# Mixture-of-experts tail: when the closing sum's loads start, and which engine issues them

## The chip, the cores and the metric

The kernel runs on one core of a Trainium2 chip. A core has TensorE (PE, matmuls), VectorE (DVE, elementwise work and reductions), ScalarE (ACT, activations, and a queue that issues DMAs), GpSimd (POOL, elementwise work and indirect DMAs), SyncE (SP, which only issues DMAs and waits), and 16 DMA engines that serve the queues of all of them. The metric is the device time of one execution in microseconds (us), less is better. A profile is one execution with its own time; its span runs from the first instruction to the last.

## What is computed

The input `x` has 16 sequences of 128 tokens with 256 channels: 2048 rows. Two blocks follow one another, each added to its input:

```python
x = x + attn(cond(x, W, A, Bm, scalings, itok_B_0_6), Wq, bq, Wk, bk, Wv, bv, Wo, bo)
x = x + ffn(cond2(x, itok_B_0_15, W, b), router_weight, ..., down_proj_bias)

# ffn: 16 experts, each token goes to 4 of them
logits = x @ router_weight.T + router_bias
top_val, top_idx = jax.lax.top_k(logits, 4)
top_val = jax.nn.softmax(top_val, axis=-1)
gate_up = einsum('th,ehd->etd', x, gate_up_proj) + gate_up_proj_bias
gate, up = min(gate_up[..., ::2], 7), clip(gate_up[..., 1::2], -7, 7)
out = einsum('etd,edh->eth', (up + 1) * gate * sigmoid(1.702 * gate), down_proj) + down_proj_bias
out = (out * router_scores.T[:, :, None]).sum(axis=0)
```

`cond` is a linear layer with a low-rank adapter chosen by sequence, `attn` causal attention with 16 heads, `cond2` a linear layer whose weights are chosen by sequence. All of it is float32.

## The kernel before

Attention runs first, a loop over the 16 sequences that takes about half of the span. Its result for a sequence (`x1`) is stored as that sequence's rows of the output `out`. The router's choice for each token gives it four places in `x_sorted`, a buffer in HBM that is grouped by expert; GpSimd scatters the rows there, each with its token's number and its gates.

**Tiles.** The experts' work goes by tiles of 128 rows of one expert. The number of tiles, `NT`, is fixed at 79: 2048 x 4 / 128 = 64, and up to 15 more because each expert's rows are rounded up to whole tiles. With these inputs the router sends 472, 516, 517, 554, 548, 559, 544, 420, 616, 425, 412, 700, 381, 427, 504 and 597 rows to the 16 experts; rounded up to tiles of 128 each, that is 4, 5, 5, 5, 5, 5, 5, 4, 5, 4, 4, 6, 3, 4, 4 and 5 tiles: 73. So tiles 0 to 72 hold rows, and the last six, 73 to 78, are spare: they are computed like the others, from a tile of zeros, and their rows are added to 128 padding rows behind the 2048 real ones. The compiled program doesn't know the 73; which tile belongs to which expert is worked out at run time by VectorE in two plans. The first (`PLAN1`) covers the 32 early tiles, from the counts of the first 12 sequences. The second (`PLAN2`) runs in small steps between the tiles 11 to 20: `late_counts`, `tiles_of` (rows to tiles), `late_running_count` (`cum`, the running sum of tiles over the experts, less what the early tiles took), `experts_past` and so on to `in_range`; at `ROW_AT + 2`, tile 20, the plan is copied to one row (`plan`, kept in the tile `BT`), from which the engines read it into registers.

**One tile.** SyncE loads its rows from `x_sorted` (`load_one`, 16 buffers, so tile t waits for the add of tile t - 16). TensorE transposes (L655), multiplies with the expert's gate and up weights (L662), transposes again (L673) and multiplies with the down weights (L704). VectorE adds biases, clips and gates (L1132 to L1159) and writes the tile's result to `yb`, one of four buffers (`y_out`, L1148), for which the add of the tile four before must have landed. GpSimd then adds these rows to HBM with an indirect DMA (`add`, L482): even tiles go to `out`, odd ones to `more_rows`, an internal buffer that was set to zero. Adds to the same one of these two accumulators go one at a time: each waits for the landing of the one before, counted by `s_added[0]` (`out`) and `s_added[1]` (`more_rows`), 16 for each landing.

**Closing sum.** When all adds have landed, `out[row] + more_rows[row]` is formed for the 2048 rows: five stages (`STAGE_ROWS`, rows per partition), each loading its part of both accumulators into `We`, where the weights of the first six experts were, summing on VectorE (L1402) and storing back to `out`. SyncE waits for all 40 adds of the even tiles and then loads the parts of `out` (L428). ScalarE waits for all 39 adds of the odd tiles, issues the loads of `more_rows` (L969), and then, stage by stage, waits for the sum and stores it (L972). The order on each engine is that of the code; nothing reorders it.

```python
sp.wait_ge(s_added[0], 16 * ((NT + 1) // 2))
for n in range(STAGES):
    sp.dma_start(stage[n][0], stage_rows(out, n)).then_inc(s_sum_in[n], 16)
...
act.wait_ge(s_added[1], 16 * (NT // 2))
for n in range(STAGES):
    act.dma_start(stage[n][1], stage_rows(more_rows, n)).then_inc(s_sum_in[n], 16)
```

Of the kernel before, what the change touches and what calls it, by code (L numbers as in the profile page):

```python
# [6 lines left out]
I32 = mybir.dt.int32  # L7
U32 = mybir.dt.uint32
ALU = mybir.AluOpType
# [15 lines left out]
E = 16  # L25
# [5 lines left out]
NT = ROWS * TOPK // 128 + E - 1  # L31
# [9 lines left out]
PLAN_COLS = 96  # L41
# [4 lines left out]
PADROWS = 128  # L46
ACCS = 2
OWN = ROWS // 128
STAGE_ROWS = (4, 4, 4, 2, 2)
STAGES = len(STAGE_ROWS)  # L50
STAGE_FIRST = tuple(sum(STAGE_ROWS[:n]) for n in range(STAGES))

# [1 line left out]
def adaln_attn_moe(nc: bass.Bass, a, out):  # L54

    ctx = ExitStack()
    with ctx:
# [6 lines left out]
        def sem(name):  # L64
            return ctx.enter_context(nc.semaphore(name))
# [43 lines left out]
        BT = sb("BT", [RANK, H + 1])  # L109
# [50 lines left out]
        t_r = sb("t_r", [128, 1])  # L160
        tile_of = sb("tile_of", [128, 2])

        plan = BT[0:1, 0:2 * PLAN_COLS + E].bitcast(I32)
        plan_rows = plan[:, 0:2 * PLAN_COLS].rearrange("o (w t) -> o w t", w=2)
        first_pad = plan[:, 2 * PLAN_COLS:2 * PLAN_COLS + E]
        Wa = We[:, (E - HELD) * WE:(E - HELD) * WE + ADS * C * H]
        xa = oT[0:RANK, 0, :]
        lora_A = We[:, 0:H]
# [59 lines left out]
        s_passed = sem("waits_passed")  # L228
        s_plan = sem("plan_steps")
        s_planrow = sem("plan_on_one_row")  # L230
        s_first_pad = sem("first_pad_rows_known")
        s_pads = sem("pad_rows_behind_experts_stored")
        s_loaded = [sem(f"tile_loaded{i}") for i in range(RING)]
# [13 lines left out]
        def stand_alone(eng, *waits):  # L247


            for s, v in waits:  # L250
                wait(eng, s, v)
            eng.sem_inc(s_passed, 1)
# [38 lines left out]
        def stage_rows(r, n):  # L291

            return r[0:ROWS].rearrange("(p b) h -> p (b h)", b=OWN)[:, STAGE_FIRST[n] * H:(STAGE_FIRST[n] + STAGE_ROWS[n]) * H]

# [8 lines left out]
        def _(sp):  # L303
# [119 lines left out]
            for k in range(EARLY // GROUP + (NT // GROUP - EARLY // GROUP) // 2 * 2, NT // GROUP + 1):  # L423
                load(k, k % 2, k // 2)

            sp.wait_ge(s_added[0], 16 * ((NT + 1) // 2))
            for n in range(STAGES):
                sp.dma_start(stage[n][0], stage_rows(out, n)).then_inc(s_sum_in[n], 16)  # L428


        @block.gpsimd
# [409 lines left out]
        def _(act):  # L841
# [122 lines left out]
            act.activation(scratch[:], small[:, 0:1], ACT.Sigmoid)  # L964
            steps(act, GATES_AT, NT + 1, GATES_AT, NT - 3, tstep)

            act.wait_ge(s_added[1], 16 * (NT // 2))
            for n in range(STAGES):
                act.dma_start(stage[n][1], stage_rows(more_rows, n)).then_inc(s_sum_in[n], 16)  # L969
            for n in range(STAGES):  # L970
                act.wait_ge(s_sum_done, n + 1)
                act.dma_start(stage_rows(out, n), stage[n][0]).then_inc(s_sum_out, 16)  # L972
# [4 lines left out]
        def _(dve):  # L977
# [189 lines left out]
            def then(m):  # L1167
                m.then_inc(s_plan, 1)
                n[0] += 1

            def so_far():
                dve.wait_ge(s_plan, n[0])
# [51 lines left out]
            def late_running_count():  # L1224
                running_count()
                so_far()
                then(dve.tensor_tensor(out=cum[:], in0=cum[:], in1=early_left[:], op=ALU.subtract))

            def late_hops():
                so_far()  # L1230
# [120 lines left out]
            for t in range(4, STATIC):  # L1351
                u = t % RING
                if t % GROUP == 0:
                    e = experts_of(mybir.EngineType.DVE, t // GROUP)
                if t == RANK_AT + 2:
                    wait(dve, f["y_ready"], RANK_AT + 1)
                    ranked(B - 1, YB[u % 2][:, H:H + E])
                if t == COUNTS_AT + 2:
                    wait(dve, f["y_ready"], COUNTS_AT + 1)
                    late_counts(u % 2)  # L1360
                if t == ROW_AT + 2:
                    assert n[0] == PLAN2_TILES
                    wait(dve, f["y_ready"], ROW_AT + 1)
                    wait(dve, s_planrow, 2)
                    then(dve.tensor_copy(plan_rows[:, :, PLAN_AT + EARLY:PLAN_AT + EARLY + LATE_COLS],
                                         YB[u % 2][0:1, H:H + 2 * LATE_COLS].rearrange("o (w t) -> o w t", w=2)))
                    assert n[0] == PLAN2
                tstep(t, u, t // RING, lambda back, u=t % GROUP: e(u - back))
                if t == 4:
                    place_slots(B - 2, 0)  # L1370
                if t == 5:
                    place_gates(B - 2, 0)
                if t == 6:
                    choose(B - 1)
                if t == 7:
                    choose_mask(B - 1)
                if t == 8:
                    left_of_early()
                if t == RANK_AT + 3:
                    place_slots(B - 1, 1)  # L1380
                if t == RANK_AT + 4:
                    place_gates(B - 1, 1)
                if t == COUNTS_AT + 3:
                    tiles_of()
                if t == COUNTS_AT + 4:
                    late_running_count()
                if t == COUNTS_AT + 5:
                    experts_past()
                    late_hops()
                if t == COUNTS_AT + 6:  # L1390
                    pick_expert()
                    skip(hop)
                if t == COUNTS_AT + 7:
                    skipped()
                    late_tile()
                if t == COUNTS_AT + 8:
                    in_range()
            tile_steps(dve, mybir.EngineType.DVE, STATIC // GROUP, (NT - 1) // GROUP, NT + 2, tstep)

            for n in range(STAGES):  # L1400
# [87 lines left out]
```

## Time and profile before

| | us |
|---|---|
| median of 3 runs | 538.26 (536.62 to 538.7) |
| the profiled execution | 537.75 |
| its span | 535.9 |
| TensorE busy | 491.2 (92%) |
| VectorE busy | 411.0 (77%) |
| ScalarE busy | 251.9 (47%) |
| GpSimd busy | 260.7 (49%) |

The page also has the span in 40 equal slices of 13.4 us. TensorE is busy for nine tenths or more in nearly all of them, one tenth in the last but one and none in the last; the DMA engines move 166 and then 343 GB/s in these two, after 48 to 97 in the six before. Granted clock is 0.971 over the span. The chain of work that ended last is followed back from the last instruction: at each step to what released it. In the rows below, L428 and the like are lines of the kernel before, a bracket behind an instruction tells how long its engine was idle before it and what ended that, and SPq, ACTq are the queues from which SyncE and ScalarE issue DMAs.

### The profile page before, as it was taken

Reading aid. Unit: us, or ns where it says so; the run is one execution under the profiler, and the core shown is the slowest. Engines: PE = TensorE matmul, PEld = TensorE weight load, DVE = VectorE, ACT = ScalarE, POOL = GpSimd, SP = SyncE. Lnnn points to the kernel's source line nnn. Section 1 sums busy time; section 2 is a strip of 40 time slices with the busy share of each in tenths; the row PEclk is TensorE's granted clock in tenths of the full one; section 3 lists DMA queues with packets and bytes.
Section 4 is the critical chain, followed back from the end, with each engine's and each line's share of the span. In section 5 each row is a group of like instructions: output and inputs, shape, how many; then the busy total and the mean of one; then the engine's idle time right before and its main releaser. Section 6 shows DMA issues by size and latency. Waiting matters only on the chain.

```text
span 535.9 us, 11275 instructions
## 1 busy us (share of the span) xinstructions
PE 491.2 (92%) x2676; PEld 326.5 (61%) x2677; DVE 411.0 (77%) x1133; ACT 251.9 (47%) x820; POOL 260.7 (49%) x196
## 2 busy tenths in 40 slices
PE   8799999999999999999799999999999999999910
PEld 4567677766676777665466555666666566666510
DVE  3677777878877778798479988888888878888813
ACT  1466667666666676666434433333333333333300
POOL 0233655544666555445317665555555454555530
PEclk9899999999999999999799999999999999999975
DMA  6944545556654555227636589645555655644378
GB/s 213 356 155 158 151 153 186 167 190 208 208 196 144 162 180 180 91 93 262 220 96 112 104 178 194 103 87 97 83 86 95 98 84 85 97 62 48 40 166 343
DMA packets 50801, 79.47 MB, mean 148 GB/s; under 512 B 6450, under 2 KB 37570, under 8 KB 50498
## 3 DMA queue, kind: packets, MB, share of 16 engines
q1 hardware_dynamic: 34882, 55.60, 33.6%
q0 software_dynamic: 14448, 19.31, 21.2%
q10 hardware_dynamic: 1440, 4.19, 2.0%
q8 instruction: 13, 0.21, 0.2%
q14 instruction: 18, 0.15, 0.1%
HBM read 49.29 MB, written 28.23 MB: 145 GB/s over the span
## 4 chain that ended last, share of the span: by engine, by line
PE 65%; DVE 16%; issue 6%; DMA 5%; ACT 5%; DVEq 1%; POOL 0%; SPq 0%; ACTq 0%; POOLq 0%
PE bank L662 21%; PE bank L704 10%; PE bank L602 6%; PE bank L620 5%; ACT P L858 4%; PE bank L637 4%; PE bank L627 3%; PE bank L655 3%; PE bank L673 3%; PE bank L535 2%; DVE nmax L997 2%; DVE P L992 2%; DVE rsum L1005 2%; PE bank L609 2%; DMA We<-out_rows 1%
## 5 line engine op out<-in xcount | busy, mean ns | idle before, releaser
L662 PE MATMUL bank<-We,xT 128*128 x316 | 149.7, 595 | 0.0
L449 POOL TENSOR_TENSOR kM<-kT,small 128x1024 f32<-128x1024 f32 x32 | 60.0, 1896 | 113.0 <-ACT kT L871 100.9
L858 ACT ACTIVATE P<-P,nmax 128x128 f32<-128x128 f32 x256 | 92.1, 394 | 43.5 <-DVE nmax L997 39.6
L704 PE MATMUL bank<-We,PT 128*128 x316 | 82.3, 383 | 2.0 <-ACT PT L895 1.8
L662 PEld LDWEIGHTS bank<-We,xT 128*128 128x128 f32 x316 | 54.2, 192 | 37.2 <-issue 37.2
L454 POOL DMA_INDIRECT x_sorted<-x,slot_row x64 | 63.3, 990 | 23.9 <-issue 16.6
L885 ACT ACTIVATE xT<-bank 128x256 f32<-128x256 f32 x79 | 30.3, 384 | 91.6 <-PE bank L655 90.1
L620 PE MATMUL bank<-kM,qT 128*128 128x512 f32 x128 | 64.1, 605 | 0.0
L704 PEld LDWEIGHTS bank<-We,PT 128*128 128x128 f32 x316 | 54.0, 190 | 8.8 <-issue 4.5
L865 ACT ACTIVATE PT<-bank 128x512 f32<-128x512 f32 x64 | 37.9, 592 | 29.9 <-PE bank L627 29.1
L637 PE MATMUL bank<-PT,vpad 128*32 128x128 f32 x512 | 41.2, 283 | 6.0 <-ACT PT L865 6.0
L997 DVE TENSOR_REDUCE nmax<-P 128x4 f32<-128x512 f32 x64 | 43.8, 684 | 1.7
L992 DVE TENSOR_TENSOR P<-bank,patterns 128x512 f32<-128x512 f32 x64 | 43.5, 679 | 0.6 <-PE bank L620 0.5
L1132 DVE TENSOR_TENSOR WT<-bank,be 128x512 f32<-128x512 f32 x40 | 27.7, 692 | 19.4 <-PE bank L662 17.2
L627 PE MATMUL bank<-small,P 128*128 128x128 f32 x256 | 40.1, 280 | 0.6 <-ACT P L858 0.6
L637 PEld LDWEIGHTS bank<-PT,vpad 128*32 128x32 f32 x512 | 23.6, 110 | 24.9 <-ACT PT L865 21.5
L627 PEld LDWEIGHTS bank<-small,P 128*128 128x128 f32 x256 | 30.0, 143 | 6.7 <-issue 3.6
L1023 DVE COPY oT<-bank 64x128 f32<-64x128 f32 x64 | 18.2, 285 | 20.6 <-PE bank L637 20.0
L1132 DVE TENSOR_TENSOR WvT<-bank,be 128x512 f32<-128x512 f32 x39 | 26.9, 691 | 8.7 <-PE bank L662 8.7
L890 ACT ACTIVATE PT<-WT 128x256 f32<-128x256 f32 x40 | 16.7, 416 | 35.6 <-DVE WT L1137 35.5
L482 POOL DMA_INDIRECT out_rows<-WqT,kM x10 | 16.2, 1620 | 29.7 <-DVE WqT L1148 27.2
L895 ACT ACTIVATE PT<-bank 128x256 f32<-128x256 f32 x79 | 29.0, 367 | 3.0 <-PE bank L673 3.0
(164 smaller groups left out, 882.8 us busy)
## 6 DMA issues: line engine op xcount, KB each, us to landing
We<-in_experts SPq DMA_DIRECT2D x16, 768.0 KB, 6.0
be<-in_expert_biases SPq DMA_DIRECT2D x16, 384.0 KB, 7.7
kM<-x_sorted SPq DMA_DIRECT2D x35, 136.5 KB, 2.8
P<-x_sorted SPq DMA_DIRECT2D x35, 136.5 KB, 2.6
W<-in_W SPq DMA_DIRECT2D x16, 256.0 KB
x_sorted<-in_pad_tile SPq DMA_DIRECT2D x17, 136.5 KB, 5.0
more_rows<-xb SPq DMA_DIRECT2D x1, 2176.0 KB, 9.7
xT<-in_xT SPq DMA_DIRECT2D x16, 128.0 KB
```

The lines of the kernel that those rows point to most:

```text
L449: pool.tensor_tensor(out=kM[:, c], in0=kT[:, c, :].unsqueeze(1).broadcast_to([128, CH, S]), in1=kmask[:].unsqueeze(2).broadcast_to([128, C ...
L454: pool.indirect_dma_start(out=x_sorted, out_offset=bass.IndirectOffsetOnAxis(ap=slot_row[bp][:, j:j + 1], axis=0), in_=x2[bp][:], in_offse ...
L620: pe.matmul(SC[g][:], qT[:, c, :], kM[:, c, n:n + GH, :].rearrange("p e t -> p (e t)"), start=True, stop=True).then_inc(z["scores_ready"], 1)
L627: m = pe.transpose(PB[g % 2][:, n * S:(n + 1) * S], P[:, g, n, :], ident[:])
L637: m = pe.matmul(PB[g % 2][at_row:at_row + 2 * HD, 0:S], v, PT[g % 2][:, n, :], start=(n % 2 == 0), stop=(n % 2 == 1))
L662: return pe.matmul(GU[par][:], xgT[par][:, c * 128:(c + 1) * 128], We[:, bass.ds(e * WE + c * 2 * D, 2 * D)], start=(c == 0), stop=(c == C ...
L704: m = pe.matmul(YB[par][:, 0:H], hhT[par][:, c * 128:(c + 1) * 128], We[:, bass.ds(e * WE + (C * 2 * D + c * H), H)], start=(c == 0), stop ...
L858: m = act.activation(P[:, g, n, :], P[:, g, n, :], ACT.Exp, bias=nmax[:, g, n:n + 1], accum_out=summed)
L865: act.activation(PT[g % 2][:].rearrange("q h t -> q (h t)"), PB[g % 2][:], ACT.Copy)\
L992: dve.tensor_tensor(out=P[:, g], in0=SC[g][:].rearrange("q (h t) -> q h t", h=GH), in1=causal.rearrange("q (h t) -> q h t", h=GH), op=ALU. ...
L997: dve.tensor_reduce(out=nmax[:, g], in_=P[:, g], axis=AX.X, op=ALU.max, negate=True).then_inc(z["max_done"], 1)
L1132: dve.tensor_tensor(out=g2, in0=GU[par][:], in1=be[:, bass.ds(e * BE, 2 * D)], op=ALU.add)\
```

## The change

The wait ahead of the closing sum's loads now asks only for the landings of those tiles that hold rows. VectorE computes their number for each accumulator from `cum` in the second plan: with T tiles, (T + 1) // 2 even and T // 2 odd ones, times 16 (`half_count`, `rows_landed`, four more columns of `plan`). SyncE reads both into a register and waits for them; then it issues all ten loads, in turns from `out` and `more_rows`. ScalarE issues only the stores. SyncE's waits for all adds come after the loads. The stages are of 2, 4, 4, 4 and 2 rows instead of 4, 4, 4, 2 and 2. The sums on VectorE stay behind the work of the last tile in its order.

```diff
--- before.py
+++ after.py
@@ -46,7 +46,7 @@
 PADROWS = 128
 ACCS = 2
 OWN = ROWS // 128
-STAGE_ROWS = (4, 4, 4, 2, 2)
+STAGE_ROWS = (2, 4, 4, 4, 2)
 STAGES = len(STAGE_ROWS)
 STAGE_FIRST = tuple(sum(STAGE_ROWS[:n]) for n in range(STAGES))
 
@@ -160,9 +160,11 @@
         t_r = sb("t_r", [128, 1])
         tile_of = sb("tile_of", [128, 2])
 
-        plan = BT[0:1, 0:2 * PLAN_COLS + E].bitcast(I32)
+        plan = BT[0:1, 0:2 * PLAN_COLS + E + 2 * ACCS].bitcast(I32)
         plan_rows = plan[:, 0:2 * PLAN_COLS].rearrange("o (w t) -> o w t", w=2)
         first_pad = plan[:, 2 * PLAN_COLS:2 * PLAN_COLS + E]
+        half_count = plan[:, 2 * PLAN_COLS + E:2 * PLAN_COLS + E + ACCS]
+        rows_landed = plan[:, 2 * PLAN_COLS + E + ACCS:2 * PLAN_COLS + E + 2 * ACCS]
         Wa = We[:, (E - HELD) * WE:(E - HELD) * WE + ADS * C * H]
         xa = oT[0:RANK, 0, :]
         lora_A = We[:, 0:H]
@@ -228,6 +230,7 @@
         s_passed = sem("waits_passed")
         s_plan = sem("plan_steps")
         s_planrow = sem("plan_on_one_row")
+        s_rows_landed = sem("landings_of_tiles_with_rows_known")
         s_first_pad = sem("first_pad_rows_known")
         s_pads = sem("pad_rows_behind_experts_stored")
         s_loaded = [sem(f"tile_loaded{i}") for i in range(RING)]
@@ -423,9 +426,15 @@
             for k in range(EARLY // GROUP + (NT // GROUP - EARLY // GROUP) // 2 * 2, NT // GROUP + 1):
                 load(k, k % 2, k // 2)
 
+            sp.wait_ge(s_rows_landed, 4)
+            for w in range(ACCS):
+                covering = sp.value_load(rows_landed[0:1, w:w + 1], min_val=16, max_val=(NT + 1 - w) // 2 * 16)
+                stand_alone(sp, (s_added[w], covering))
+            for n in range(STAGES):
+                for w in range(ACCS):
+                    sp.dma_start(stage[n][w], stage_rows((out, more_rows)[w], n)).then_inc(s_sum_in[n], 16)
             sp.wait_ge(s_added[0], 16 * ((NT + 1) // 2))
-            for n in range(STAGES):
-                sp.dma_start(stage[n][0], stage_rows(out, n)).then_inc(s_sum_in[n], 16)
+            sp.wait_ge(s_added[1], 16 * (NT // 2))
 
 
         @block.gpsimd
@@ -964,9 +973,6 @@
             act.activation(scratch[:], small[:, 0:1], ACT.Sigmoid)
             steps(act, GATES_AT, NT + 1, GATES_AT, NT - 3, tstep)
 
-            act.wait_ge(s_added[1], 16 * (NT // 2))
-            for n in range(STAGES):
-                act.dma_start(stage[n][1], stage_rows(more_rows, n)).then_inc(s_sum_in[n], 16)
             for n in range(STAGES):
                 act.wait_ge(s_sum_done, n + 1)
                 act.dma_start(stage_rows(out, n), stage[n][0]).then_inc(s_sum_out, 16)
@@ -1224,7 +1230,18 @@
             def late_running_count():
                 running_count()
                 so_far()
+                for w in range(ACCS):
+                    dve.tensor_scalar(out=half_count[:, w:w + 1], in0=cum[0:1, E - 1:E], scalar1=float(1 - w), scalar2=None, op0=ALU.add)\
+                        .then_inc(s_rows_landed, 1)
+                dve.wait_ge(s_rows_landed, 2)
                 then(dve.tensor_tensor(out=cum[:], in0=cum[:], in1=early_left[:], op=ALU.subtract))
+
+            def landings_with_rows():
+
+                dve.tensor_scalar(out=half_count, in0=half_count, scalar1=1, scalar2=None, op0=ALU.arith_shift_right)\
+                    .then_inc(s_rows_landed, 1)
+                dve.wait_ge(s_rows_landed, 3)
+                dve.tensor_scalar(out=rows_landed, in0=half_count, scalar1=16.0, scalar2=None, op0=ALU.mult).then_inc(s_rows_landed, 1)
 
             def late_hops():
                 so_far()
@@ -1395,6 +1412,8 @@
                     late_tile()
                 if t == COUNTS_AT + 8:
                     in_range()
+                if t == COUNTS_AT + 9:
+                    landings_with_rows()
             tile_steps(dve, mybir.EngineType.DVE, STATIC // GROUP, (NT - 1) // GROUP, NT + 2, tstep)
 
             for n in range(STAGES):
```

The two places where instructions move, and one where some are added, as the programs have them. SyncE at the end of its program; before, from the last load of a tile's rows on (`P` is one of the buffers of rows, `We` holds the stages, `ISA` is a wait or register instruction):

```order
L361 ISA [waits rows_added0]
L361 DMA P<-x_sorted 128x273
L428 DMA We<-out_rows 128x1024 [waits rows_added0]
L428 DMA We<-out_rows 128x1024 x2
L428 DMA We<-out_rows 128x512 x2
L57 UNCONDITIONAL_BRANCH
```

Here each accumulator's loads stand behind the wait for all of its adds. SyncE at the same place now, from the last load of a tile's rows on, without the end, which has loads in the same turns down to 128x512 and then a branch that waits for `rows_added1` and `rows_added0`:

```order
L364 DMA P<-x_sorted 128x273
L431 TENSOR_LOAD BT [waits landings_of_tiles_with_rows_known]
L431 ISA x2
L431 TENSOR_LOAD BT [waits rows_added0]
L431 ISA x2
L435 DMA We<-out_rows 128x512 [waits rows_added1]
L435 DMA We<-more_rows 128x512
L435 DMA We<-out_rows 128x1024
L435 DMA We<-more_rows 128x1024
L435 DMA We<-out_rows 128x1024
L435 DMA We<-more_rows 128x1024
L435 DMA We<-out_rows 128x1024
```

All ten loads stand behind two register loads (`BT` holds the plan) and the waits for counts; the waits for all adds stand behind the loads.

ScalarE at the end of its program, before, from the last two activations of the tiles on:

```order
L895 ACTIVATE PT<-bank 128x256 [waits y_ready,hhT_ready] x2
L969 DMA We<-more_rows 128x1024 [waits rows_added1]
L969 DMA We<-more_rows 128x1024 x2
L969 DMA We<-more_rows 128x512 x2
L972 DMA out_rows<-We 128x1024 [waits sums_done] x3
L972 DMA out_rows<-We 128x512 [waits sums_done] x2
L57 UNCONDITIONAL_BRANCH [waits sums_stored]
```

The loads of `more_rows` wait here for all odd tiles, ahead of the stores. ScalarE at the same place now:

```order
L904 ACTIVATE PT<-bank 128x256 [waits y_ready,hhT_ready] x2
L978 DMA out_rows<-We 128x512 [waits sums_done]
L978 DMA out_rows<-We 128x1024 [waits sums_done] x3
L978 DMA out_rows<-We 128x512 [waits sums_done]
L57 UNCONDITIONAL_BRANCH [waits sums_stored]
```

Its five loads are gone, and the stores follow the tiles' work directly.

VectorE after the work of tile 14, before (`cum` is the running count; the last rows belong to tile 15):

```order
L1159 SCALAR_TENSOR_TENSOR W_0<-WT,PT 128x256 [waits hhT_ready,uclip_done,glu_done]
L1182 SCALAR_TENSOR_TENSOR cum<-one_e,ntilef 128x16 [waits plan_steps]
L1227 TENSOR_TENSOR cum<-cum,early_left 128x16 [waits plan_steps]
L1132 ISA [waits hh_done,gu_ready]
L1132 TENSOR_TENSOR WvT<-bank,be 128x512
L1137 TENSOR_SCALAR WvT<-WvT 128x256 [waits gub_done]
```

The subtraction follows the running count directly. VectorE at the same place now:

```order
L1165 SCALAR_TENSOR_TENSOR W_0<-WT,PT 128x256 [waits hhT_ready,uclip_done,glu_done]
L1188 SCALAR_TENSOR_TENSOR cum<-one_e,ntilef 128x16 [waits plan_steps]
L1234 TENSOR_SCALAR BT<-cum 1x1 [waits plan_steps]
L1234 TENSOR_SCALAR BT<-cum 1x1
L1237 TENSOR_TENSOR cum<-cum,early_left 128x16 [waits landings_of_tiles_with_rows_known]
L1138 ISA [waits hh_done,gu_ready]
L1138 TENSOR_TENSOR WvT<-bank,be 128x512
L1143 TENSOR_SCALAR WvT<-WvT 128x256 [waits gub_done]
```

Two instructions of one element each, into the plan, have come between the running count and the subtraction, and the subtraction waits for them. Two more, of two elements, stand after tile 19, ahead of the copy of the plan.

## Rows read from the trace of the kernel before

**Rows 1.** Part 4 of the page: the chain that ended last, by engine.

```profile
PE 65%; DVE 16%; issue 6%; DMA 5%; ACT 5%; DVEq 1%; POOL 0%; SPq 0%; ACTq 0%; POOLq 0%
```

**Rows 2.** The chain from 480 us on, in order: start us, us, what.

```profile
513.76 0.03 POOLq L252
513.79 0.52 issue
514.32 0.22 POOLq L57
514.54 5.94 DMA out_rows<-WoT,P
520.48 0.02 issue
...
521.38 7.86 DMA We<-out_rows
```

**Rows 3.** Instructions from 490 us on, in order: start us, us, what [idle before].

```profile
498.17 1.64 POOL L482 DMA_INDIRECT out_rows<-WqT,P  x1 [1.50 <-DVE WqT L1148]
...
504.88 1.55 POOL L482 DMA_INDIRECT out_rows<-WoT,P  x1 [2.24 <-issue]
...
512.77 0.48 DVE L1148 SCALAR_TENSOR_TENSOR WoT<-be,P,bank 128x256 f32<-128x256 f32 x1 [1.55 <-PE bank L704]
514.54 1.55 POOL L482 DMA_INDIRECT out_rows<-WoT,P  x1 [0.95 <-DMA out_rows<-WqT,P]
515.82 2.82 ACTq L969 DMA_DIRECT2D We<-more_rows  x5
520.50 2.42 SPq L428 DMA_DIRECT2D We<-out_rows  x5
526.65 5.04 DVE L1402 TENSOR_TENSOR We<-We 128x1024 f32<-128x1024 f32 x5 [13.40 <-DMA We<-out_rows]
527.91 4.90 ACTq L972 DMA_DIRECT2D out_rows<-We  x5
```

**Rows 4.** Busy time by 2 us; the last two columns: DMA share, GB/s.

```profile
512.00:514.00 2.00, 0.51 (x3) 0.11 (x1) 0.48 (x1) 0.00 (x0) 1.55 (x1) 1.00 0.63 70
...
518.00:520.00 2.00, 0.00 (x0) 0.00 (x0) 0.00 (x0) 0.00 (x0) 0.00 (x0) 0.50 0.98 312
520.00:522.00 2.00, 0.00 (x0) 0.00 (x0) 0.00 (x0) 0.00 (x0) 0.00 (x0) 0.50 1.03 408
...
532.00:534.00 2.00, 0.00 (x0) 0.00 (x0) 0.00 (x0) 0.00 (x0) 0.00 (x0) 0.50 0.98 389
534.00:536.00 2.00, 0.00 (x0) 0.00 (x0) 0.00 (x0) 0.00 (x0) 0.00 (x0) 0.50 0.14 51
```

**Rows 5.** DMA issues between 497 and 499 us; the last number: us to landing.

```profile
out_rows<-WqT,P POOLq DMA_INDIRECT x1, 3.9
```

**Rows 6.** GpSimd's DMA queue, 490 to 536 us: packets, MB, share of 16 engines.

```profile
q0 software_dynamic: 1440, 1.31, 25.5%
```

**Rows 7.** DMA queues from 520.5 to 521 us; q10 is ScalarE's.

```profile
q10 hardware_dynamic: 61, 0.20, 100.6%
```

**Rows 8.** DMA queues from 518.5 to 519 us; q0 is GpSimd's.

```profile
q10 hardware_dynamic: 31, 0.13, 71.9%
q0 software_dynamic: 25, 0.02, 28.8%
```

**Rows 9.** DMA queues from 518 to 518.5 us.

```profile
q10 hardware_dynamic: 20, 0.08, 51.1%
q0 software_dynamic: 20, 0.02, 39.2%
```

**Rows 10.** Instructions of VectorE after tile 14's work.

```profile
316.15 0.18 DVE L1182 TENSOR_TENSOR_SCAN cum<-one_e,ntilef 128x16 f32<-128x16 f32 x1
...
316.37 0.18 DVE L1227 TENSOR_TENSOR cum<-cum,early_left 128x16 f32<-128x16 f32 x1
```

**Rows 11.** VectorE's copy of the second plan to one row, after tile 19's work.

```profile
333.14 0.24 DVE L1365 CAST BT<-bank 1x94 int32<-1x94 f32 x1 [1.47 <-PE bank L704]
```

## The prediction

> **What bounds the kernel now.** I read the chain of work that ended last first. Over the whole span 65% of it is TensorE and 5% DMA [rows 1], so most of the program is bound by the matmuls, and nothing in this change touches them. The change lives in the last 37 us, so I then read the chain there in order of time [rows 2], the instructions in order of time [rows 3] and the DMA engines in stretches of 2 us [rows 4].
>
> They tell this. VectorE finishes the last tile (tile 78) at 512.77 + 0.48 = 513.25 us [rows 3]. From there on no arithmetic is left but the closing sum, and yet the span runs to 535.9 us: 22.7 us. First the add of tile 78 is issued (514.54) and takes 5.94 us to land [rows 2, 3]. ScalarE starts the loads of `more_rows` at 515.82, when the add of tile 77 has landed; SyncE starts those of `out` only at 520.50, 0.02 us after tile 78 landed [rows 2, 3]. The chain then waits 7.86 us for these loads [rows 2]; VectorE's first sum starts at 526.65, the stores go out from 527.91, and the span ends 8.0 us later [rows 3]. The DMA engines carry 312 GB/s from 518 to 520 us, 408 from 520 to 522 and still 389 from 532 to 534, with a busy share of 0.98 to 1.03 [rows 4]. So the tail is one block of DMA work that runs at the engines' rate from its start to its end. Before it, from 512 to 514 us, they moved 70 GB/s [rows 4]. Who starts that block earlier, without adding to it, ends earlier by as much.
>
> **The start of the block moves.** With these inputs 73 of the 79 tiles hold rows (counted in the section on the kernel), so the new wait asks for 37 landings in `out` and 36 in `more_rows`, and the one that comes last is the add of tile 72. It is issued at 498.17 [rows 3] and lands 3.9 us later [rows 5]: 502.07. SyncE then still has one register load and a passed wait before its first DMA. No row shows that on SyncE. One bound is what SyncE took between a landing and a DMA without a register load, 0.02 us [rows 2]; the nearest row for the rest is GpSimd, which needed 0.03 + 0.52 + 0.22 = 0.77 us from the landing of tile 76 to its next add, register work included [rows 2]. Twice that, 1.54, is my upper bound. I take 0.77, as it is the same kind of step: the first load of the sum goes out at 502.84. That was 515.82, so the block starts 12.98 us earlier.
>
> **The block itself.** Its old length, from the first load issued to the end of the span, is 535.90 - 515.82 = 20.08 us. The bytes stay the same: ten loads, five stores. The ten loads now stand in SyncE's queue alone, where before ScalarE had five. SyncE issued five in 2.42 us [rows 3], so ten need 4.84; ScalarE's queue alone already drew 410 GB/s (61 packets in half a microsecond, 100.6% busy) before SyncE's data came [rows 7], so one queue does not slow the block: price 0. The order of the stages (2, 4, 4, 4, 2 rows) makes the first sum half as long; VectorE is free for it at 513.25, when about half the loads should be there, and its five sums take 5.04 us [rows 3], against loads and stores that need three times that. So the sums stay in the shade of the transfers, and the chain of the last stage (load, sum, store) is as long as before: price 0, and if that cover fails, up to one sum of about 1.2 us.
>
> **What the block now meets.** Before, one add (tile 78) ran into it, and part of that add's packets were already gone. Now tiles 74 to 78 add their rows beside it: four more whole adds and the missing part of the fifth, 4.2 in all. What does an add cost a busy set of DMA engines? Ten adds near the end took 25.5% of 16 engines over 46 us in 1440 packets [rows 6]: 1.17 us of all engines each, 144 packets each. That is the lower price. The upper one comes from the one place where an add met these loads. From 518.5 to 519 us, 25 packets of the add and 31 of the load went through [rows 8], against 61 of the load alone [rows 7]: 30 load packets were lost to 25, 1.2 for each, so 173 for an add, and at 61 in half a microsecond that is 1.42 us. From 518 to 518.5 it was 20 and 20 [rows 9]: 41 lost to 20, so 295 for an add, 2.42 us; but there the engines were 51.1 + 39.2 = 90% busy, since the load had only begun. Most of the new adds will meet loads in full flow, so I take 1.42: 4.2 x 1.42 = 6.0 us. Ends: 4.2 x 1.17 = 4.9 and 4.2 x 2.42 = 10.2.
>
> A rule to set beside it: the Trainium skill, page DMA: Bandwidth & Descriptors, section Queues, rings and completion order, says that each DMA engine takes turns between queue rows by whole packets of several descriptors and drains one before it goes on. By that the nine records that an add leaves on each engine would go in one turn and cost only their own time, the 1.17 us, and the sum would be 1.1 us lower; the 20 beside 20 records of [rows 9] speak for finer turns.
>
> **The rest.** VectorE gets two instructions of one element each after tile 14 and two of two elements after tile 19. A dependent small step there costs 0.22 us from start to start [rows 10]; I count 0.06 + 0.22 = 0.28 us for the pair and its wait after tile 14 (0.06 being an estimate for one that depends on nothing before it). Queued behind it are the subtraction and the bias add of tile 15, on which TensorE's tile 17 waits; I charge 0.2 us, between 0 and 0.28. The pair after tile 19 stands where VectorE sat idle for 1.47 us before copying the plan [rows 11]: 0. ScalarE loses five issues (2.82 us, [rows 3]) that nothing waited for. SyncE's new waits for all adds at its end stop nothing that is queued: tile 78's add should have landed long before the stores.
>
> **Where the spare adds could bite instead.** Adds into one accumulator go one at a time, so 74, 76 and 78 are a chain from 504.88 [rows 3]. At 5.94 us each, as measured beside loads [rows 2], and 0.77 between them, the last lands at 504.88 + 3 x 5.94 + 2 x 0.77 = 524.2, before the end of the stores. VectorE needs tile 74's landing before it writes tile 78 at 512.77; 504.88 + 5.94 = 510.8 leaves 1.9 us.
>
> **The sum.** 12.98 - 6.0 - 0.2 = 6.8 us. The span goes from 535.9 to 529.1, the profiled execution from its 537.75 us to 530.95. That execution lies 0.5 us under the median of the runs shown, 538.26; against that median it is 531.5. I predict 531.3, between the two. With the low prices (0.02 and 4.9, nothing on VectorE) the gain is 13.73 - 4.9 = 8.8; with the high ones 12.21 - 10.2 - 0.28 = 1.7.
>
> **The rivals.**
> - The adds cost the block little or nothing, because they run in gaps that the engines have anyway (records of two queues overlap, and shares come to 1.03). Then the gain is 9 to 13 us: 525 to 529. Against it: 30 packets lost to 25 [rows 8]. 0.17.
> - The adds cost near 2.42 us, or the block gets a hole while loads, sums and stores wait for each other. Gain 1.7 to 4: 534 to 536.5. For it: three queues compete after the first store, and no row shows that. 0.20.
> - Slower, or nothing, because the plan counts more tiles than hold rows (the tiles that only pad). If the count is 79, all ten loads wait for tile 78: they start at 520.48 + 0.77 instead of 515.82, 5.4 us later, and about 1.1 us of the last add no longer disturbs them: 542. It decides from a count of 78 on, where the start is that of ScalarE's loads now. Against it: the running count rounds each expert up to whole tiles, no more. 0.06.
> - Slower by the chain of adds: if each landing beside the loads takes over 9.8 us, the chain 74, 76, 78 ends after 535.9; at 11 us it ends at 539.4, a time of 541. For it: the add of tile 78 went from 3.9 to 5.94 us when only its second half met loads [rows 2, 5]. 0.04.
>
> **How the numbers follow.** My forecast, 529 to 534, has 0.53. The range 526.5 to 535.5 takes in most of the first rival and most of the second and leaves out some 0.18. A change of 0.5% is about what a measurement of this kernel can tell. Faster by over 0.5% (under 535.6): the forecast, the first rival, two thirds of the second: 0.83. Within: the rest of the second, and small counts between: 0.09. Slower: 0.08.
>
> **What would show it.** In the new profile SyncE's first load of the sum should stand at about 503 us, the DMA share near 1 from about 505 to the end, the adds of 74 to 78 landing in 5 to 6 us, VectorE's first sum straight behind the last tile at 513.3, and the last add landed before the last store. The working is wrong if the loads start after 510 (the count), if VectorE waits over 2 us between the last tile and the first sum or between sums (the block has holes), if the last tile on VectorE comes later than 514 (the adds hold up tiles), or if the block from first load to end is under 23 us or over 30 (the price of an add).

## The result

| | before | after |
|---|---|---|
| median of 20 runs each, us | 536.96 (532.79 to 540.04) | 531.92 (529.93 to 535.14) |
| the profiled execution, us | 537.75 | 531.46 |
| its span, us | 535.9 | 529.4 |

The ratio is 0.9918, with a 95% interval of 0.99 to 0.9936: faster by 0.8%, 4.4 us. The changed kernel ran twice more beside the kernel before, in other groups of runs, at 0.9866 (0.9825 to 0.9908) and 0.99 (0.9864 to 0.9935). I had predicted 531.3, a gain of 6.8 us. The two traces differ by 6.5 us, nearly the predicted amount; the ratios of the three groups of runs give 4.4 to 7.2 us.

The span ends where I had said, at 529.4 against 529.1. It does so for another reason than mine.

### The profile page after: what moved, and what is told of

Same layout as the page of the kernel before. It is cut to its first block, busy times and chain, and to the rows that moved or that the text cites. A ratio compares the mean times of both kernels' runs of the same rounds, so it can differ in the third digit from the quotient of the medians.

```text
span 529.4 us, 11289 instructions
## 1 busy us (share of the span) xinstructions
PE 490.5 (93%) x2676; PEld 325.4 (61%) x2677; DVE 412.3 (78%) x1137; ACT 251.8 (48%) x820; POOL 261.8 (49%) x196
## 4 chain that ended last, share of the span: by engine, by line
PE 64%; DVE 16%; issue 7%; ACT 5%; DMA 5%; SPq 1%; DVEq 1%; POOLq 0%; POOL 0%; ACTq 0%
PE bank L671 21%; PE bank L713 11%; PE bank L611 6%; PE bank L629 5%; ACT P L867 4%; PE bank L646 4%; PE bank L636 3%; PE bank L664 3%; PE bank L682 3%; PE bank L544 2%; DVE nmax L1003 2%; DVE P L998 2%; DMA more_rows<-WoT,P 2%; DVE rsum L1011 2%; PE bank L618 2%
## 5 line engine op out<-in xcount | busy, mean ns | idle before, releaser
L1138 DVE TENSOR_TENSOR WT<-bank,be 128x512 f32<-128x512 f32 x40 | 27.6, 691 | 19.7 <-PE bank L671 17.5
L899 ACT ACTIVATE PT<-WvT 128x256 f32<-128x256 f32 x39 | 16.2, 416 | 30.2 <-DVE WvT L1143 30.2
```

The lines of the kernel that those rows point to most:

```text
L1138: dve.tensor_tensor(out=g2, in0=GU[par][:], in1=be[:, bass.ds(e * BE, 2 * D)], op=ALU.add)\
```

## The profile after

First the page's line for the chain that ended last, which answers to [rows 1]: hardly any change, since the change lies in the last 33 us.

```profile
PE 64%; DVE 16%; issue 7%; ACT 5%; DMA 5%; SPq 1%; DVEq 1%; POOLq 0%; POOL 0%; ACTq 0%
```

The instructions at the end in order of time (start us, us, engine, line, what, idle before), answering to [rows 3]. L491 is the add, L435 the loads of the sum, L1154 the last step of a tile on VectorE, L1421 the sum, L978 the stores:

```profile
498.12 1.63 POOL L491 DMA_INDIRECT out_rows<-WqT,P  x1 [1.50 <-DVE WqT L1154]
...
502.70 0.35 SPq L435 DMA_DIRECT2D We<-out_rows  x1
...
504.83 1.55 POOL L491 DMA_INDIRECT out_rows<-WoT,P  x1 [2.24 <-issue]
...
508.01 0.48 SPq L435 DMA_DIRECT2D We<-more_rows  x1
...
513.01 0.48 DVE L1154 SCALAR_TENSOR_TENSOR WoT<-be,P,bank 128x256 f32<-128x256 f32 x1 [1.84 <-DMA out_rows<-WoT,P]
513.41 2.96 DVE L1421 TENSOR_TENSOR We<-We 128x512 f32<-128x512 f32 x3
513.48 2.05 POOL L491 DMA_INDIRECT out_rows<-WqT,P  x1 [4.53 <-DMA out_rows<-WoT,P]
514.13 6.59 ACTq L978 DMA_DIRECT2D out_rows<-We  x5
...
517.66 1.23 DVE L1421 TENSOR_TENSOR We<-We 128x1024 f32<-128x1024 f32 x1 [1.29 <-DMA We<-more_rows]
519.65 0.69 DVE L1421 TENSOR_TENSOR We<-We 128x512 f32<-128x512 f32 x1 [0.76 <-DMA We<-more_rows]
522.22 1.55 POOL L491 DMA_INDIRECT out_rows<-WoT,P  x1 [4.42 <-issue]
```

Down to the last tile it went as forecast. The loads start at 502.70 (forecast 502.84), VectorE's first sum stands straight behind the last tile, and it waits for loads only twice, 2.05 us in all. But look at the adds. Tile 76's add is issued at 513.48, where it was issued at 510.00 before; tile 78's at 522.22, where it was 514.54. VectorE's last tile waited 1.84 us, and the bracket names the add that it waited for. That cost little: in the kernel before it had stood idle there for 1.55 us too, for TensorE [rows 3], and counted from tile 72 this step starts 0.3 us later than before. Busy time by 2 us (PE, PEld, DVE, ACT, POOL, clock, DMA share, GB/s), answering to [rows 4], shows the DMA block and its end:

```profile
508.00:510.00 2.00, 0.96 (x6) 0.68 (x5) 1.92 (x6) 0.69 (x2) 0.95 (x1) 1.00 1.02 374
...
512.00:514.00 2.00, 0.46 (x3) 0.06 (x1) 0.99 (x2) 0.00 (x0) 0.53 (x1) 1.00 1.10 344
...
522.00:524.00 2.00, 0.00 (x0) 0.00 (x0) 0.00 (x0) 0.00 (x0) 1.55 (x1) 0.50 1.02 359
524.00:526.00 2.00, 0.00 (x0) 0.00 (x0) 0.00 (x0) 0.00 (x0) 0.00 (x0) 0.50 0.72 141
526.00:528.00 2.00, 0.00 (x0) 0.00 (x0) 0.00 (x0) 0.00 (x0) 0.00 (x0) 0.50 0.00 0
```

After 526 us no byte moves, and the span runs on to 529.4. In the kernel before, bytes moved to the end [rows 4]. So here the DMA block is not what ends last. The chain in order of time (start us, us, what) points to what does, as [rows 2] did before:

```profile
507.38 6.09 DMA more_rows<-WoT,P
513.48 4.32 DMA out_rows<-WqT,P
517.79 4.20 issue
521.99 1.78 POOLq L57
```

It no longer passes through a load, a sum or a store: it goes along the adds of spare tiles to GpSimd's queue at L57, the end of the program. The page follows it back from the end of the last instruction that it counts as work, here the last add's on GpSimd, at 521.99 + 1.78 = 523.77. What fills the 5.7 us from there to the end of the span is told by SyncE's waits (who waited for what: us, times, longest):

```profile
SPq L437 <- DMA more_rows<-WqT,P: 15.4, 1, 15.4
SPq L57 <- PEq L57: 3.1, 1, 3.1
SPq L57 <- DMA out_rows<-WoT,P: 2.1, 1, 2.1
```

SyncE saw the last add land at 526.08 and then stood 3.1 us at the end of the program, where all engines meet (PEq L57 is only the label of that meeting). Every engine has an instruction called DRAIN there. Those of the four others are over by 526.3; GpSimd's is the last. Its line in the trace after, and that in the trace before (times, then shortest, median and longest in ns, then the start in us):

```profile
L57 POOLq DRAIN  x1: 7226/7226/7226, 522.0 to 522.0; - x1
```

```profile
L57 POOLq DRAIN  x1: 9322/9322/9322, 514.3 to 514.3; - x1
```

After the change it ends at 529.22, 3.16 us after the last add's landing (526.06). In the kernel before it ends at 523.64, also 3.16 us after the last add's landing (520.48), with the stores still running until 535.5; so it was hidden.

Two numbers from each trace sum this up, and I use them for all runs below: the **block**, from the first load issued to the last store landed, and the **rest**, from there to the end of the span. Before: 515.82 to 535.50, block 19.7, rest 0.4. After: 502.70 to 525.39, block 22.7, rest 4.05.

## The experiments

Theory A: the end is set by the chain of spare adds, which land late beside the loads, and by GpSimd's drain 3.1 us behind it. Theory B, that of my prediction: the end is set by the DMA block, and each add in it costs 1.42 us.

**One part undone: all tiles.** The early wait goes, SyncE keeps all ten loads. VectorE's four small instructions go too (not shown).

```diff
-            sp.wait_ge(s_rows_landed, 4)
-            for w in range(ACCS):
-                covering = sp.value_load(rows_landed[0:1, w:w + 1], ...)
-                stand_alone(sp, (s_added[w], covering))
+            sp.wait_ge(s_added[0], 16 * ((NT + 1) // 2))
+            sp.wait_ge(s_added[1], 16 * (NT // 2))
...
```

> The changed kernel with one part undone: SyncE issues all ten loads, but waits for the adds of all 79 tiles (constants 40 and 39 landings), and VectorE's four small instructions are gone. Both theories: the loads start just after tile 78's add has landed, at about 520.5 us of the span, and with no add beside them the block takes 19.0 to 19.7 us, so the span is 539.5 to 540.5, 4 us over the kernel before, and GpSimd's end is hidden again. If SyncE's one queue is slower than two queues, the block is over 21 us and the span over 541.5.

Measured: ratio to the kernel before 1.0008 (0.9983 to 1.0033). Block 518.08 to 537.27, 19.2 us; rest 0.4; span 537.7. The 4 us that I expected to lose were 2 in the trace and none that the times can tell. I had overlooked that ScalarE's early loads used to delay the very add that SyncE waited for. Without them tile 78's add lands 3.7 us after its issue instead of 5.9 [rows 2], as the list of DMA issues from 514 to 516 us shows (the last number: us to landing):

```profile
out_rows<-WoT,P POOLq DMA_INDIRECT x1, 3.7
```

So moving the loads to one queue, with the new order of stages, is nearly free, and the gain is the early wait's.

**Without the last add.** SyncE's last wait and VectorE's wait for a free buffer leave it out too (not shown).

```diff
-            for t in range(SCATTER_AT[1] + TOPK, NT):
+            for t in range(SCATTER_AT[1] + TOPK, 78):
                 add(t)
...
```

> The changed kernel without the add of the last tile, 78, which is spare (it only adds to padding rows), all else as it was. Theory A (the end is set by the chain of spare adds and by GpSimd's drain, which ends about 3.1 us after its last landing): the last landing is then that of tile 77 at about 522, the drain ends at about 525.2, the stores at about 525, so the span is 525.2 to 526, a gain of 3.4 to 4.2 us over the changed kernel. Theory B (the end is set by the DMA block, and each add costs it 1.42 us, as I had predicted): the gain is 1.4 us, span about 528.

Measured: ratio 0.9887 (0.9844 to 0.9931), span 528.7. The last store lands at 526.69, tile 77's add at 525.33, and the drain's record ends at 528.45, 3.12 us behind. The order of events is A's: the last store lands 2.0 us before the end of the span. But the gain is B's small one: counted from VectorE's last step of tile 72 (L1148 before, L1154 after), the end comes 1.8 us earlier than in the changed kernel. I had taken tile 77's landing in the changed kernel for 522; SyncE's wait for it ends at 523.95 there, and counted from tile 72 it is no earlier here. The size alone would not have told the two theories apart.

**Without all six spare adds.** The same edit with 73 in place of 78; the waits for those adds on SyncE and VectorE go as well.

> The changed kernel without the adds of the six spare tiles, 73 to 78, which only add to padding rows; the tiles are still computed. No add is beside the loads. Theory A: the block takes its old 19.0 to 19.7 us from the first load at 502.7, so the stores land at 521.7 to 522.4 and the span is 522 to 523, a gain of 7 us; the adds had cost the block itself only 3 us, the rest was the chain and the drain. Theory B: all of the gain comes from the block, 4.8 adds of 1.42 us each, 6.8 us. The two differ in where the last store of the changed kernel lands against this one: 3 us (A) or 6.8 us (B) earlier.

Measured: ratio 0.9746 (0.9709 to 0.9782), span 520.8. Block 501.94 to 520.41, 18.5 us; rest 0.4. The instructions at the end:

```profile
512.66 4.69 DVE L1422 TENSOR_TENSOR We<-We 128x512 f32<-128x512 f32 x5
513.38 4.36 ACTq L978 DMA_DIRECT2D out_rows<-We  x5
```

All five sums run without a break behind the last tile, 4.69 us where they were spread over 6.9. Against the changed kernel the block is 4.2 us shorter and the rest 3.65 us. So five adds in the block had cost it 0.84 us each, not 1.42, and nearly half of what the spare adds cost lay behind the block. B had put all 6.8 us into the block, A 3 us. The price of an add rests on two traces; others give 0.65 to 0.9 us, since the block without adds beside it takes 19.2 us in the run with all tiles and 18.8 in the last version below, and the changed kernel's takes 22.4 to 23.0 in its three traces.

**Constant counts.** The numbers 37 and 36 are written into the program; register loads and VectorE's four instructions (not shown) go.

```diff
-                covering = sp.value_load(rows_landed[0:1, w:w + 1], ...)
-                stand_alone(sp, (s_added[w], covering))
+            sp.wait_ge(s_added[0], 16 * 37)
+            sp.wait_ge(s_added[1], 16 * 36)
...
```

> The changed kernel with the numbers of landings written into the program (37 and 36, right for these inputs alone): no register loads on SyncE and none of VectorE's four small instructions. Theory A: the loads start up to 0.7 us earlier, but the chain of adds sets the end, so the span stays within 0.5 us of the changed kernel's. Theory B: the span is shorter by the earlier start and the plan's steps, 0.7 to 1.0 us.

Measured: ratio 0.9864 (0.9835 to 0.9893). The first load goes out 0.02 us after tile 72's add landed, against 0.74 us in the changed kernel (501.96 to 502.70): that is the price of the register load, forecast at 0.77. The span, aligned as above, is 1.1 us shorter, a little over what B expected, but the ratio lies beside the lowest of the changed kernel's three groups (0.9866), and the traces of the changed kernel itself differ by 0.6 us when counted in this way. So the size doesn't tell the theories apart. The order of events in the trace is A's again: the last store lands at 522.94, the last add at 523.61, and the drain's record ends at 526.77, 3.16 us behind. A had expected no gain here; the chain of adds came out 1.1 us shorter, since the adds of tiles 76 and 78 landed in 5.5 and 5.0 us, and no run shows why.

**Why do the adds land late?** The next three runs and a control ran together. Theory C: an add waits behind load pieces already handed to the DMA engines and then takes turns with them, so smaller pieces or fewer bytes in flight let it through.

```diff
-STAGE_ROWS = (2, 4, 4, 4, 2)
+STAGE_ROWS = (2,) * 8
```

> The changed kernel with the closing sum in eight stages of two rows each: sixteen loads of 256 KB in pieces of 2 KB, eight stores. Theory C (an add that is issued beside the loads starts late because it stands behind load pieces already handed to the DMA engines, and then takes turns with them piece by piece, so smaller pieces let it through sooner): the adds of tiles 74 and 76 land in 5 to 6.5 us instead of 7.9, that of 78 by 522, GpSimd's drain ends by 525.5, and the span is 525.5 to 527, 2.5 to 4 us under the changed kernel's. Theory D (the add's delay is set by the bytes in flight or by HBM, not by the size of the pieces): the adds stay at 7 to 8 us and the span within 1 us of the changed kernel's.

```diff
             for n in range(STAGES):
+                if n >= 2:
+                    sp.wait_ge(s_sum_in[n - 2], 16 * ACCS)
                 for w in range(ACCS):
```

> The changed kernel with SyncE waiting, before it issues the loads of a stage, until those of the stage two before have landed: at most two stages (1.5 to 2 MB) are in flight instead of all 4.2 MB. If the adds wait behind all the load data that is queued, they land in 5 to 6.5 us and the span is 2 to 3 us shorter than the changed kernel's, as long as the stores still land by 525.5. If they wait only behind the little that the DMA engines have already taken up, nothing changes: adds 7 to 8 us, span within 1 us.

The same with `n - 1`:

> The changed kernel with SyncE waiting for the landing of each stage before it issues the next: at most 1 MB in flight, and a gap of some 2 us without load data between stages. In the gaps adds go through alone: 4 to 6 us each, the last lands before 522. But five gaps of 2 us make the loads end 6 to 8 us later, at 524 to 527 (518 to 519.6 in the changed kernel), and the stores end the span: 528 to 532, no better or up to 3 us worse than the changed kernel.

> The changed kernel itself, unaltered, on the same chip and in the same rounds as the variants: 0.990 to 0.994 of the kernel before, a span of 528 to 531, with GpSimd's drain ending last, 3.1 to 3.2 us after the landing of the last add.

Measured, in that order: ratios 0.9884 (0.9842 to 0.9926), 0.9888 (0.9844 to 0.9931), 0.9975 (0.9942 to 1.0008) and, for the changed kernel itself, 0.9866 (0.9825 to 0.9908). That control lies a little below the 0.990 to 0.994 expected; its trace has the drain last again, 3.16 us behind the last add's landing. The add of tile 74 in the changed kernel, with stages of two rows, and with two stages in flight, each from its list of DMA issues:

```profile
out_rows<-WoT,P POOLq DMA_INDIRECT x1, 7.9
```

```profile
out_rows<-WoT,P POOLq DMA_INDIRECT x1, 8.2
```

```profile
out_rows<-WoT,P POOLq DMA_INDIRECT x1, 6.8
```

Smaller pieces change nothing: this half of C falls. Two stages in flight shorten one add, leave tile 76's at 8.0 and stretch tile 77's to 9.1; the time is the control's. Only with one stage in flight does the trace show adds landing in 3.8 and 4.3 us (tiles 74 and 76; tiles 75, 77 and 78 take 5.9, 7.4 and 6.2), and there the loads pay for it:

```profile
505.50 0.35 SPq L437 DMA_DIRECT2D We<-out_rows  x1
...
511.20 0.34 SPq L437 DMA_DIRECT2D We<-out_rows  x1
...
517.42 0.34 SPq L437 DMA_DIRECT2D We<-out_rows  x1
...
525.48 0.34 SPq L437 DMA_DIRECT2D We<-out_rows  x1
```

Those are the first loads of stages 2 to 5, 6 to 8 us apart. The block grows from 22.7 to 31.0 us, the stores end the span, and the gain is gone: the median is 5.6 us over the control's, where I had expected 3 at most. Why an add starts late beside loads stays open. In the changed kernel the add of tile 74, issued at 504.83, has its first record at 509.67, 4.8 us after its issue; in the kernel before that took 2.1 us. From 506.5 to 509.5 there are load records alone (first fence: queue, records, MB, share of 16 engines), and then GpSimd's queue runs beside the loads nearly record for record from 510 to 512 (second fence):

```profile
q1 hardware_dynamic: 326, 1.04, 96.7%
```

```profile
q1 hardware_dynamic: 150, 0.54, 71.3%
q0 software_dynamic: 129, 0.12, 38.4%
```

The Trainium skill, page DMA: Bandwidth & Descriptors, section Queues, rings and completion order, lets an engine finish a whole packet of one queue row before it turns to another. Three microseconds without a record would fit such turns, the even mix afterwards would not; no run here shows which. Busy engines alone need not delay an add: tile 78's, issued at 522.22 beside the last stores, landed in 3.8 us while the DMA share stood at 1.02 (the row from 522 to 524 above), and in 4.0 and 3.9 us in the two other traces of the changed kernel.

**Without GpSimd's drain.** The program's block is closed without it; SyncE still waits for every landing.

```diff
-        block = ctx.enter_context(nc.Block())
+        block = ctx.enter_context(nc.Block(no_gpsimd_drain=True))
```

> The changed kernel without GpSimd's drain at the end of the program; every add's landing is still waited for by SyncE. Theory A (the span ends with that drain, which ends 3.1 to 3.2 us after the last landing of an add): the span then ends where SyncE's or ScalarE's last wait does, 0.2 to 0.5 us after the later of tile 78's landing and the last store, 2.8 to 3.2 us earlier than the changed kernel. Theory B (the DMA block sets the end, and the drain is only the last thing to be seen): the span ends within 1 us of the changed kernel's, since something else of the same length takes its place.

> The changed kernel itself once more, on the same chip and in the same rounds as the two before: 0.987 to 0.993 of the kernel before.

Measured: ratio 0.9858 (0.9818 to 0.9897), beside 0.99 (0.9864 to 0.9935) for the changed kernel in the same rounds; medians 529.66 and 531.59. That is 1.9 us, less than A's 2.8, and the two intervals overlap, so the times alone would not decide it. The traces do: counted from tile 72, the span ends 2.7 us earlier than in the trace of the changed kernel from the same rounds. In the trace the last add lands at 526.83 and the span ends at 527.3. SyncE's waits:

```profile
SPq L57 <- DMA out_rows<-WoT,P: 2.1, 1, 2.1
SPq L57 <- PEq L57: 0.2, 1, 0.2
```

The last line was 3.1 in the changed kernel. Nothing took the drain's place, as A said and B did not. The chain of adds is still last, 0.7 us behind the last store (526.16). The other runs bear A out: in the seven traces in which the drain ends last (the changed kernel three times, without the last add, constant counts, stages of two rows, two stages in flight), the span ends 3.35 to 3.39 us after the last add's landing, but anything from 2.0 to 4.1 us after the last store's.

**Spare adds left out at run time.** What the runs point to: the counts that the change made available to SyncE also tell GpSimd which adds are only padding. Not shown are the seven buffers of their own for tiles 72 to 78 and the waits that change with them.

```diff
-            for t in range(SCATTER_AT[1] + TOPK, NT):
+            for t in range(SCATTER_AT[1] + TOPK, SPARE_FROM):
                 add(t)
+            pool.wait_ge(s_rows_landed, 4)
+            covering = [pool.value_load(rows_landed[0:1, w:w + 1], ...) for w in range(ACCS)]
+            for t in range(SPARE_FROM, NT):
+                with pool.If(covering[t % ACCS] > t // ACCS * 16):
+                    add(t)
...
+SPARE_FROM = (NT - 1) // GROUP * GROUP
```

> A version for use: from tile 72 on GpSimd compares the tile with the planned number of landings and leaves out the adds of spare tiles at run time; tiles 72 to 78 write their results to seven buffers of their own, so VectorE waits for no add there. Theory A: as in the run without spare adds, the last store ends the span 18.5 to 19 us after the first load, the drain is over long before, and the span is 521 to 524, 6 to 8 us under the changed kernel's. The branches cost GpSimd up to 1 us on the way to the add of tile 72, which the loads wait for; that much is lost one for one. If branches cost more than 2 us there, the gain shrinks to 4 us.

Measured: ratio 0.9765 (0.9725 to 0.9805), median 525.0 beside 531.59 for the changed kernel in the same rounds: a further 6.6 us. The instructions at the end:

```profile
496.71 1.63 POOL L496 DMA_INDIRECT out_rows<-qT,P  x1 [1.50 <-DVE qT L1166]
...
501.33 0.35 SPq L440 DMA_DIRECT2D We<-out_rows  x1
...
511.62 4.69 DVE L1433 TENSOR_TENSOR We<-We 128x512 f32<-128x512 f32 x5
512.34 4.36 ACTq L988 DMA_DIRECT2D out_rows<-We  x5
```

The first line is tile 72's add, the last one made; it starts 1.50 us after GpSimd was free, as it does in the changed kernel, so the comparison costs nothing on the path. The block is 18.8 us, the rest 0.4. This version beats both kernels; what bounds its end is the DMA block again, 6.3 MB, moved at 343 to 422 GB/s from 504 to 518 us.

## Why the prediction was right, and where its working was not

- **The start of the block.** Forecast 12.98 us earlier, 502.84; measured 502.70. The register load on SyncE, priced at 0.77 from GpSimd's row [rows 2], took 0.74.
- **One queue, the new order of stages, SyncE's issues.** Priced at 0; the run with all tiles shows a block of 19.2 us with SyncE alone and no add in it; before it was 19.7, with most of an add. The sums did wait for loads, 2.05 us in all, but nothing hung on that.
- **VectorE's small instructions.** Forecast 0.28 us on VectorE and 0.2 on the path. The trace after shows 0.24 us from the pair to the subtraction, the later pair in the idle time ahead of the plan's copy as foreseen, and no later tile: VectorE's last step of tile 72 starts at 496.83, before at 496.88.

```profile
315.46 0.20 DVE L1234 TENSOR_SCALAR BT<-cum 1x1 int32<-1x1 f32 x2
315.70 0.18 DVE L1237 TENSOR_TENSOR cum<-cum,early_left 128x16 f32<-128x16 f32 x1
...
333.10 0.24 DVE L1382 CAST BT<-bank 1x94 int32<-1x94 f32 x1 [1.31 <-PE bank L713]
```

- **The price of an add in the block: the step that was mis-sized.** Forecast 1.42 us, bounds 1.17 and 2.42; measured 0.84 (block 22.7 against 18.5 without spare adds, five adds), and 0.65 to 0.9 over the other traces. That lies below my lower bound, the busy time of adds that run alone [rows 6]. My first rival had named what fits it: records of two queues overlap, and the DMA share stood at 1.10 from 512 to 514 us. The rows that I took it from [rows 8] were half a microsecond at the start of a load.
- **The chain of spare adds: the step that failed.** I had three landings of 5.94 us and 0.77 between, last landing 524.2, "before the end of the stores". Landings took 7.9, 8.0 and 3.8 us, the last at 526.06, after the last store (525.39). The 5.94 came from an add whose second half alone met loads; I said so among the rivals, and still used it as the price of one that meets them throughout. The fourth rival had the right mechanism. Its break-even, 9.8 us a landing, was the one for a kernel slower than before, and it counted nothing behind the last landing; landings of 8 us already set the end.
- **The drain: not in the working at all.** Its 3.1 us lay hidden under the stores before. A chain that ends on GpSimd was compared with the stores' end as if both ended at their last byte.
- **The sum.** Forecast 26.1 us from the first load to the end of the span, 25.7 of them the block (0.4 lies behind the last store in the kernel before). Measured 22.7 for the block, 3.0 us less, and 4.05 behind it, 3.65 us more. The two errors nearly cancel, so the time was right by luck while its cause was not. Of the signs that I had listed, the start of the loads and the first sum came out; the landings of the adds and the last add ahead of the last store did not, and the DMA share came to 1 only at 508 us, not at 505. The bounds for the price of an add, 23 and 30 us to the end of the span, did not notice: 26.7 us lies between them, made of other parts.
- **The size of the gain.** 6.8 us forecast, 6.5 between the traces, 4.4 (3.4 to 5.4) by the ratio of the first group of runs. The forecast was made on three runs of before with a median of 538.26; twenty runs have 536.96.
- **The third rival.** With all 79 tiles waited for I had put the kernel at 542. The run with all tiles took 537.91, since without ScalarE's early loads beside it the last add lands 2.2 us sooner after its issue; no register is loaded there either.

## What to carry to other kernels

When a load is moved ahead of work that it need not wait for, price not only the load: follow the work that it now runs beside to its own end, with landing times measured under full load, and include what the engine that issued it still does at the end of the program. Work that only pads is worth leaving out, not merely not waiting for: the count that let the loads go early let GpSimd drop the adds, and that gave about as much again as the early loads.

## What the runs showed of the hardware

- GpSimd's drain at the end of the program ended 3.11 to 3.16 us after the landing of its last indirect DMA in all twelve traces that have it (3.16 before and after). With it the span ended 3.4 us behind that landing when nothing else came later, without it 0.5 us.
- An accumulating indirect DMA of 128 rows of 1 KB landed 3.5 to 4.1 us after its issue with no loads of the sum beside it. Beside a full queue of loads it took 7.4 to 8.2 us (tiles 74 to 77 in the three traces of the changed kernel and with stages of two rows), whether the loads go in pieces of 2 or 4 KB; with constant counts, tiles 76 and 77 took 5.5 and 6.5. Beside the last stores, tile 78's took 3.8 to 4.0 us in the changed kernel. Its cost to the block of loads and stores was only 0.65 to 0.9 us each.
- Loads can hold up an add that was issued before them: ScalarE's early loads in the kernel before cost tile 78's add 2.2 us (5.9 against 3.7). With constant counts the loads began 0.9 us after the issue of tile 73's add, which then took 5.1 us.
